# Normalised attention sums to SBUF, and a new order of loads and steps on every engine

### Which function is being tuned?

```python
def reference(x, ctx, Wq, bq, Wk, bk, Wv, bv, Wo, bo, kernel, scale):   # x, ctx: 16 x 128 x 1024, f32
    # 32 query heads, 8 key/value heads, head size 32
    q = layernorm(x) @ Wq + bq
    k, v = ctx @ Wk + bk, ctx @ Wv + bv
    w = softmax(einsum('bhgqd,bhkd->bhgqk', q, k) / sqrt(32))
    x = x + einsum('bhgqk,bhkd->bhgqd', w, v) @ Wo + bo
    h = layernorm(x)
    h = concatenate([h[..., :819], -4 * h[..., 819:]])
    return x + scale * (h @ kernel)        # kernel: 1024 x 1024 of zeros and ones
```

### What does the change do?

`y_norm` writes the normalised sums to a new SBUF buffer `yn` and no longer back to `bank_y`; `y_out` and `y_lo` read them there, and `attend` and the last transposes wait for `yn_ready` instead of `y_ready`. In the loads, x row 0 comes second and x row 1 behind chunk 1, the constants behind chunk 2, and wo chunks are mixed among the wq chunks. Chunk 0 is taken by TensorE in two steps, keys before the transposes of x row 0 and values after. The low splits are shared out anew: VectorE makes 15 of the 25 (before 5), GpSimd 10 (before 20). The filler becomes 19 and 22 transposes (before 20 and 16). The orders of all four engines' steps are written anew. The diff:

```diff
--- before.py
+++ after.py
@@ -37,11 +37,11 @@
 
 KVX_CUT = TOK + KV
 RAW_CHUNKS = (
-    [("kvx", 0, 0, KVX_CUT), ("kvx", 0, KVX_CUT, KVX)] + [("kvx", k, 0, KVX) for k in range(1, KC)]
-    + [("wq", m) for m in range(J * G)] + [("wo", m) for m in range(J * G)]
+    ("kvx", 0, 0, KVX_CUT), ("kvx", 0, KVX_CUT, KVX), ("kvx", 1, 0, KVX), ("kvx", 2, 0, KVX),
+    ("kvx", 3, 0, KVX), ("kvx", 4, 0, KVX), ("kvx", 5, 0, KVX), ("kvx", 6, 0, KVX), ("kvx", 7, 0, KVX),
+    ("wq", 0), ("wq", 1), ("wo", 0), ("wq", 2), ("wq", 3), ("wq", 4), ("wq", 5), ("wo", 1), ("wo", 2),
+    ("wq", 6), ("wo", 3), ("wq", 7), ("wo", 4), ("wo", 5), ("wo", 6), ("wo", 7),
 )
-C_WQ = RAW_CHUNKS.index(("wq", 0))
-C_WO = RAW_CHUNKS.index(("wo", 0))
 RAW = 7
 WQN = 3
 
@@ -54,70 +54,69 @@
 PARTS = tuple((b, j, h) for j in range(J) for b in range(NB) for h in range(2))
 FFN_COLS = (((0, HALF), (HALF, D)), ((0, HALF), (HALF, D - P), (D - P, D)))
 FFN_FIRST = (0, len(FFN_COLS[0]))
-N_WARM = 20
+N_WARM = 19
 C16 = UQ // HD
 
 LOADS = (
-    ("raw", 0), ("raw", 1), ("raw", 2), ("x", 0), ("raw", 3), ("raw", 4), ("raw", 5), ("x", 1), ("raw", 6),
-    ("raw", 7), ("raw", 8), ("raw", 9), ("raw", 10), ("raw", 11), ("raw", 12), ("raw", 13), ("const", 0),
-    ("raw", 14), ("raw", 15), ("raw", 16), ("raw", 17), ("raw", 18), ("raw", 19), ("raw", 20), ("raw", 21),
-    ("raw", 22), ("raw", 23), ("raw", 24), ("bo", 0),
+    ("raw", 0), ("x", 0), ("raw", 1), ("raw", 2), ("x", 1), ("raw", 3), ("const", 0), ("raw", 4), ("raw", 5),
+    ("raw", 6), ("raw", 7), ("raw", 8), ("raw", 9), ("raw", 10), ("raw", 11), ("raw", 12), ("raw", 13),
+    ("raw", 14), ("raw", 15), ("raw", 16), ("raw", 17), ("raw", 18), ("bo", 0), ("raw", 19), ("raw", 20),
+    ("raw", 21), ("raw", 22), ("raw", 23), ("raw", 24),
 )
 
 POOL_STEPS = (
-    ("split_lo", 2), ("inv_std", 0), ("split_lo", 4), ("split_lo", 5), ("inv_std", 1), ("split_lo", 7),
-    ("split_lo", 8), ("split_lo", 9), ("split_lo", 10), ("split_lo", 11), ("split_lo", 12), ("split_lo", 13),
-    ("split_lo", 14), ("split_lo", 15), ("split_lo", 16), ("split_lo", 17), ("split_lo", 18), ("split_lo", 19),
-    ("split_lo", 20), ("load_ffn",), ("add_bo", 0), ("add_bo", 1), ("split_lo", 21), ("split_lo", 22),
-    ("split_lo", 23), ("inv_std", 2), ("inv_std", 3),
+    ("inv_std", 0), ("split_lo", 2), ("inv_std", 1), ("split_lo", 14), ("split_lo", 16), ("split_lo", 17),
+    ("split_lo", 18), ("split_lo", 20), ("split_lo", 21), ("add_bo", 0), ("load_ffn",), ("split_lo", 22),
+    ("add_bo", 1), ("split_lo", 23), ("split_lo", 24), ("inv_std", 2), ("inv_std", 3),
 )
 
 ACT_STEPS = (
-    ("split_hi", 0), ("split_hi", 1), ("split_hi", 2), ("split_hi", 3), ("split_hi", 4), ("split_hi", 5),
-    ("xt_out", 0, 0), ("split_hi", 6), ("split_hi", 7), ("xt_out", 0, 1), ("split_hi", 8), ("split_hi", 9),
-    ("xt_out", 1, 0), ("split_hi", 10), ("xt_out", 1, 1), ("split_hi", 11), ("k_out", 0), ("k_out", 1),
-    ("split_hi", 12), ("q_out", 0), ("q_out", 1), ("split_hi", 13), ("split_hi", 14), ("q_out", 2),
-    ("exps", 0, 0), ("exps", 0, 1), ("q_out", 3), ("split_hi", 15), ("q_out", 4), ("split_hi", 16),
-    ("split_hi", 17), ("split_hi", 18), ("q_out", 5), ("y_out", 0), ("exps", 1, 0), ("exps", 1, 1),
-    ("q_out", 6), ("split_hi", 19), ("split_hi", 20), ("q_out", 7), ("exps", 2, 0), ("exps", 2, 1),
-    ("y_out", 1), ("split_hi", 21), ("split_hi", 22), ("split_hi", 23), ("y_out", 2), ("split_hi", 24),
-    ("exps", 3, 0), ("exps", 3, 1), ("scale_ffn",), ("y_out", 3), ("x2t_out", 0, 0), ("x2t_out", 0, 1),
+    ("split_hi", 0), ("split_hi", 1), ("split_hi", 2), ("xt_out", 0, 0), ("xt_out", 0, 1), ("split_hi", 3),
+    ("split_hi", 4), ("split_hi", 5), ("xt_out", 1, 0), ("split_hi", 6), ("split_hi", 7), ("xt_out", 1, 1),
+    ("split_hi", 8), ("split_hi", 9), ("split_hi", 10), ("split_hi", 11), ("k_out", 0), ("k_out", 1),
+    ("split_hi", 12), ("q_out", 0), ("split_hi", 13), ("q_out", 1), ("split_hi", 14), ("split_hi", 15),
+    ("split_hi", 16), ("q_out", 2), ("exps", 0, 0), ("exps", 0, 1), ("q_out", 3), ("split_hi", 17),
+    ("split_hi", 18), ("split_hi", 19), ("split_hi", 20), ("q_out", 4), ("exps", 1, 0), ("exps", 1, 1),
+    ("y_out", 0), ("q_out", 5), ("split_hi", 21), ("q_out", 6), ("split_hi", 22), ("split_hi", 23),
+    ("exps", 2, 0), ("exps", 2, 1), ("y_out", 1), ("q_out", 7), ("split_hi", 24), ("exps", 3, 0),
+    ("exps", 3, 1), ("y_out", 2), ("scale_ffn",), ("y_out", 3), ("x2t_out", 0, 0), ("x2t_out", 0, 1),
     ("x2t_out", 1, 0), ("x2t_out", 1, 1),
 )
 
 DVE_STEPS = (
-    ("split_lo", 0), ("split_lo", 1), ("x_stats", 0), ("split_lo", 3), ("x_norm", 0), ("make_masks",),
-    ("x_stats", 1), ("split_lo", 6), ("x_norm", 1), ("xt_out", 0, 0), ("xt_out", 0, 1), ("xt_out", 1, 0),
-    ("xt_out", 1, 1), ("v_out", 0), ("v_out", 1), ("key_max", 0, 0), ("key_max", 0, 1), ("spread_max", 0),
-    ("totals", 0), ("inverse", 0), ("key_max", 1, 0), ("key_max", 1, 1), ("y_norm", 0), ("spread_max", 1),
-    ("y_lo", 0), ("key_max", 2, 0), ("key_max", 2, 1), ("totals", 1), ("spread_max", 2), ("inverse", 1),
-    ("y_norm", 1), ("y_lo", 1), ("key_max", 3, 0), ("key_max", 3, 1), ("totals", 2), ("x2_add", 0),
-    ("inverse", 2), ("y_norm", 2), ("spread_max", 3), ("x2_add", 1), ("y_lo", 2), ("split_lo", 24),
-    ("x2_add", 2), ("totals", 3), ("inverse", 3), ("y_norm", 3), ("y_lo", 3), ("x2_add", 3), ("x2_add", 4),
-    ("x2_stats", 0, 0), ("make_scale",), ("x2_add", 5), ("x2_stats", 0, 1), ("x2_var", 0), 
-    ("x2_norm", 0), ("x2_add", 6), ("x2_stats", 1, 0), ("x2t_out", 0, 0), ("x2t_out", 0, 1), ("x2_add", 7),
-    ("x2_stats", 1, 1), ("x2_var", 1), ("x2_norm", 1), ("x2t_out", 1, 0), ("ffn_out", 0, 0), ("x2t_out", 1, 1),
-    ("ffn_out", 0, 1), ("ffn_out", 1, 0), ("ffn_out", 1, 1), ("ffn_out", 1, 2),
+    ("split_lo", 0), ("x_stats", 0), ("x_norm", 0), ("split_lo", 1), ("xt_out", 0, 0), ("x_stats", 1),
+    ("split_lo", 3), ("x_norm", 1), ("split_lo", 4), ("xt_out", 0, 1), ("split_lo", 5), ("split_lo", 6),
+    ("make_masks",), ("xt_out", 1, 0), ("split_lo", 7), ("split_lo", 8), ("xt_out", 1, 1), ("split_lo", 9),
+    ("v_out", 0), ("split_lo", 10), ("split_lo", 11), ("v_out", 1), ("split_lo", 12), ("split_lo", 13),
+    ("make_scale",), ("key_max", 0, 0), ("key_max", 0, 1), ("spread_max", 0), ("split_lo", 15), ("totals", 0),
+    ("key_max", 1, 0), ("key_max", 1, 1), ("spread_max", 1), ("inverse", 0), ("y_norm", 0), ("split_lo", 19),
+    ("y_lo", 0), ("totals", 1), ("key_max", 2, 0), ("key_max", 2, 1), ("spread_max", 2), ("inverse", 1),
+    ("y_norm", 1), ("y_lo", 1), ("totals", 2), ("key_max", 3, 0), ("key_max", 3, 1), ("x2_add", 0),
+    ("spread_max", 3), ("inverse", 2), ("y_norm", 2), ("x2_add", 1), ("x2_add", 2), ("y_lo", 2), ("totals", 3),
+    ("inverse", 3), ("y_norm", 3), ("y_lo", 3), ("x2_add", 3), ("x2_add", 4), ("x2_stats", 0, 0),
+    ("x2_add", 5), ("x2_stats", 0, 1), ("x2_var", 0), ("x2_norm", 0), ("x2_add", 6), ("x2_stats", 1, 0),
+    ("x2t_out", 0, 0), ("x2_add", 7), ("x2t_out", 0, 1), ("x2_stats", 1, 1), ("x2_var", 1), ("x2_norm", 1),
+    ("x2t_out", 1, 0), ("x2t_out", 1, 1), ("ffn_out", 0, 0), ("ffn_out", 0, 1), ("ffn_out", 1, 0),
+    ("ffn_out", 1, 1), ("ffn_out", 1, 2),
 )
 
 PE_STEPS = (
-    ("kv_chunk", 0), ("keep_warm", 16), ("kv_chunk", 1), ("kv_chunk", 2),
-    ("transpose_x", 0, 0), ("transpose_x", 0, 1), ("kv_chunk", 3), ("kv_chunk", 4), ("kv_chunk", 5),
-    ("transpose_x", 1, 0), ("transpose_x", 1, 1), ("kv_chunk", 6), ("kv_chunk", 7), ("q_head", 0, 0, 8),
+    ("kv_keys", 0), ("keep_warm", 22), ("transpose_x", 0, 0), ("transpose_x", 0, 1), ("kv_values", 0),
+    ("kv_chunk", 1), ("kv_chunk", 2), ("transpose_x", 1, 0), ("kv_chunk", 3), ("transpose_x", 1, 1),
+    ("kv_chunk", 4), ("kv_chunk", 5), ("kv_chunk", 6), ("kv_chunk", 7), ("q_head", 0, 0, 8),
     ("q_head", 1, 0, 8), ("q_head", 2, 0, 2), ("scores", 0), ("q_head", 2, 2, 8), ("q_head", 3, 0, 2),
-    ("turn_max", 0), ("q_head", 3, 2, 7), ("add_max", 0), ("q_head", 3, 7, 8), ("q_head", 4, 0, 3),
-    ("attend", 0, 0), ("attend", 0, 1), ("q_head", 4, 3, 4), ("scores", 1), ("q_head", 4, 4, 8),
-    ("q_head", 5, 0, 6), ("turn_max", 1), ("q_head", 5, 6, 8), ("q_head", 6, 0, 3), ("add_max", 1),
-    ("q_head", 6, 3, 8), ("q_head", 7, 0, 1), ("scores", 2), ("q_head", 7, 1, 3), ("attend", 1, 0),
-    ("attend", 1, 1), ("q_head", 7, 3, 4), ("project", 0, 0, 1), ("turn_max", 2), ("q_head", 7, 4, 8),
-    ("add_max", 2), ("project", 0, 1, 2), ("scores", 3), ("attend", 2, 0), ("project", 0, 2, 3),
-    ("attend", 2, 1), ("project", 0, 3, 4), ("project", 1, 0, 3), ("turn_max", 3), ("project", 1, 3, 4),
-    ("project", 2, 0, 2), ("add_max", 3), ("project", 2, 2, 4), ("attend", 3, 0), ("attend", 3, 1),
+    ("turn_max", 0), ("q_head", 3, 2, 7), ("add_max", 0), ("q_head", 3, 7, 8), ("q_head", 4, 0, 2),
+    ("attend", 0, 0), ("attend", 0, 1), ("scores", 1), ("q_head", 4, 2, 8), ("q_head", 5, 0, 2),
```

(56 more changed lines are left out.)

### What does the profiler show before the change?

The page is one execution under the profiler, slowest core; times in us unless marked ns, Lnnn a source line. Parts: engine busy times, 40 slices in busy tenths (PEclk is TensorE's granted clock), DMA queues, the critical chain, the costliest instruction groups (busy, mean ns, idle before and its releaser), DMA issues.

```text
span 108.5 us, 1856 instructions; the slowest of 8 cores (106.7 to 108.5 us)
## 1 busy us (share of the span) xinstructions
PE 100.2 (92%) x744; PEld 78.1 (72%) x744; DVE 59.6 (55%) x103; ACT 44.3 (41%) x58; POOL 55.5 (51%) x39
## 2 busy tenths in 40 slices
PE   4997699599999999999999599999999999999991
PEld 4996598499998976998767345865778886464470
DVE  0215676942207704983387666897765676746131
ACT  4320846783740574298902980069320004031000
POOL 4006499999988445379998999940000020200000
PEclk9999999999999999999999859999999999999999
DMA  2999999999997624233770598000000000002222
GB/s 77 199 274 287 349 323 315 337 344 338 325 299 233 205 69 148 59 140 119 190 275 2 140 379 248 11 0 0 6 0 0 0 0 0 0 0 99 100 97 97
DMA packets 5944, 16.51 MB, mean 152 GB/s; under 512 B 560, under 2 KB 1072, under 8 KB 5936
## 3 DMA queue, kind: packets, MB, share of 16 engines
q1 hardware_dynamic: 4896, 14.29, 41.3%
q0 software_dynamic: 1040, 2.10, 6.4%
HBM read 14.29 MB, written 1.05 MB: 141 GB/s over the span
## 4 chain that ended last, share of the span: by engine, by line
PE 75%; DMA 8%; POOL 5%; DVE 4%; SPq 2%; ACT 2%; issue 2%
PE s_all L734 12%; PE bank_a L636 11%; PE bank_b L703 10%; PE bank_a L703 10%; PE bank_b L636 10%; DMA raw<-kvx 8%; PE bank_y L684 5%; PE s_all L654 5%; POOL kvx_s L266 4%; PE bank_d L687 2%; DVE xn L446 2%; PE s_all L670 2%; SPq L290 2%; PE s_all L611 1%; PE s_all L600 1%
## 5 line engine op out<-in xcount | busy, mean ns | idle before, releaser
L266 POOL TENSOR_TENSOR wq_s<-raw,wq_s 128x1024 fp32r<-128x1024 f32 x8 | 19.1, 2398 | 7.7 <-ACT wq_s L345 7.7
L266 POOL TENSOR_TENSOR wo_s<-raw,wo_s 128x1024 fp32r<-128x1024 f32 x7 | 16.5, 2384 | 0.0
L467 DVE TRANSPOSE_TENSOR_REDUCE block_max<-s_all 128x32 f32<-128x1024 f32 x8 | 9.5, 1223 | 9.6 <-PE s_all L654 9.6
L316 POOL TENSOR_TENSOR rstd<-ve,minus_half 128x1 f32<-128x1 f32 x4 | 2.9, 734 | 22.4 <-DVE ve L436 22.4
L266 POOL TENSOR_TENSOR kvx_s<-raw,kvx_s 128x768 fp32r<-128x768 f32 x5 | 10.1, 2035 | 7.4 <-ACT kvx_s L345 7.3
L734 PE MATMUL s_all<-ffn_s,xnt 128*128 128x512 f16 (+1 forms) x64 | 13.5, 366 | 0.0
L636 PE MATMUL bank_b<-xt,wq_s 128*128 128x256 f32 x96 | 13.4, 288 | 0.0
L636 PE MATMUL bank_a<-xt,wq_s 128*128 128x256 f32 x96 | 13.2, 287 | 0.0
L636 PEld LDWEIGHTS bank_a<-xt,wq_s 128*128 128x128 f32 x96 | 12.0, 191 | 1.3 <-issue 1.3
L703 PE MATMUL bank_a<-wo_s,y_s 128*128 128x512 f32 x48 | 12.9, 403 | 0.0
L636 PEld LDWEIGHTS bank_b<-xt,wq_s 128*128 128x128 f32 x96 | 12.1, 191 | 1.0 <-issue 1.0
(11 more groups left out here) (82 smaller groups left out, 139.1 us busy)
## 6 DMA issues: line engine op xcount, KB each, us to landing
raw<-wq SPq DMA_DIRECT2D x8, 512.0 KB, 8.3
raw<-wo SPq DMA_DIRECT2D x8, 512.0 KB, 4.5
raw<-kvx SPq DMA_DIRECT2D x7, 384.0 KB, 9.3
ffn_s<-ffn_w POOLq DMA_DIRECT2D x1, 2048.0 KB, 9.8
x_s<-x SPq DMA_DIRECT2D x2, 512.0 KB, 8.6
out<-x_s SPq DMA_DIRECT2D x3, 256.0 KB, 2.1
bo_s<-bo SPq DMA_DIRECT2D x1, 512.0 KB, 5.8
raw<-kvx SPq DMA_DIRECT2D x1, 256.0 KB, 3.3
```

Source lines behind the costliest of these rows:

```text
L266: engine.tensor_tensor(raw_part(i, LO), raw_whole(i), raw_part(i, HI).bitcast(F32), ALU.subtract).then_inc(done, 1)
L316: pool.tensor_tensor(rstd[i % NB][:, :], ve[:, :], minus_half[:, :], ALU.pow).then_inc(ln_rstd, 1)
L467: dve.tensor_reduce(block_max[:, 2 * h:2 * h + 2, HI, :], s_all[:, 2 * h:2 * h + 2, :].rearrange("p u (c s) -> p u c s", s=HD), AX, ALU.ma ...
```

### How fast was the old version?

| what | value |
| --- | --- |
| time, median of 3 runs | 111.29 us (110.85 to 111.57) |
| the profiled execution's time | 110.26 us |
| its span, slowest core (7) | 108.5 us |
| spans of cores 0 to 7 | 107.5, 106.7, 107.1, 107.1, 106.9, 107.3, 107.3, 108.5 us |
| granted clock of cores 0 to 7 | 1.000, 1.000, 0.983, 1.000, 0.998, 1.000, 1.000, 0.984 |
| busy: PE, DVE, ACT, POOL | 100.2, 59.6, 44.3, 55.5 us |
| chain of waits by engine | PE 75%, DMA 8%, POOL 5%, DVE 4%, SP queue 2%, ACT 2%, issue 2% |
| HBM read and written | 14.29 MB, 1.05 MB |

### Did it help?

Slower: a run takes 6.3% more time than it did.

The changed kernel takes 117.53 us (median of 4 runs, 116.79 to 118.25) against 111.07 us before: the ratio is 1.063, with a 95% interval of 1.048 to 1.078. It is 6.5 us slower. The profiled execution took 116.97 us; its spans are 113.4 to 115.2 us, and all eight cores show a granted clock of 0.94 to 0.97, where six of eight had shown 0.998 or more. Medians and ratios here leave out executions in a slower state, those over 1.5% above the fastest of their kernel or with one half of the chip disturbed at a lower clock; they are 124.77 us with the buffer alone, 108.02 and 108.33 us with GpSimd waiting in front, 116.36 us with the load moved, and three of the kernel before.

A forecast was written before the change was run, and what follows sets the result against it. TensorE was taken to bound the kernel, so gains could come only where it idles or is slow: 1.1 + 1.25 + 0.4 = 2.75 us off 111.29 gives 108.5 us, range 106.8 to 111.2.

The forecast's parts named there:

- The SBUF buffer "gives nothing by itself": Sums in SBUF free their bank one ScalarE and one VectorE step sooner; no chain wait on it, so nothing gained.
- The front: Before the query heads: x earlier removes a 1.21 us gap; heads from 25.41 to about 24.3 us, gaining 1.1 us.
- The terms behind that point: From chunk 2 at 14 us: six chunks of twice 0.72 us, 1.2 us of transposes, heads at about 24.3 us.
- The middle: At scores(3): attend(2) ahead of it removes the 1.25 us wait; 0.4 us of some 1.7 us clock loss counted.
- The strongest way to the other side: VectorE's fifteen splits delay maxima and totals, ctx chunks eat front's gain: four 1 us waits, 112.5 us; slower had 0.11.
- The sum: Whole kernel: front 1.1, middle 1.25 and 0.4 make 2.75 us off 111.29, or 108.5 us.

### Why was the prediction wrong?

The prediction was 108.5 us (106.8 to 111.2); the kernel takes 117.53 us, 6% slower than before. The step that failed is the one that put the SBUF buffer at nothing.

The main cause is one instruction. VectorE normalises the attention sums unit by unit and then subtracts their rounded high part from them, which gives the low part. With the normalised sums in SBUF, the subtraction that makes the low part of unit 1 reads both inputs from SBUF while GpSimd works there, and it takes 10.24 us instead of 0.69 us. TensorE stands still for 8.2 us, and its clock falls to half: the next twelve projection matmuls take 5.3 us instead of 2.8. With the new orders kept and nothing added but a wait of GpSimd for that low part, behind the issue of its load, the subtraction took 0.69 us and the kernel 106.96 us, 3.3% faster than before. With the buffer alone in the old kernel it took 10.24 us, and the kernel 120.51 us.

- **The SBUF buffer "gives nothing by itself".** This step failed, in both directions. It was judged only as the freeing of a bank, by who waits for the bank. What an instruction reads was left out: beside GpSimd's run the subtraction took 0.69 us with one input in the bank and 10.24 us with both in SBUF. And in the new orders the buffer is worth something once the hold is gone: with the sums back in the bank the kernel took 112.79 us, 5.8 us more than with the buffer and the added wait, and its trace shows three waits of the attention sums for the bank, 5.0 us together. In the old orders, where no attention sums waited for the bank, the buffer with the same added wait gave 111.61 us against 110.55: there it gained nothing, as forecast.
- **The front, 1.1 us to be gained.** It missed. The query heads start at 24.1 to 25.6 us on the eight cores (median 24.9 us), before at 24.8 to 25.8 us (median 25.4 us): 0.4 us, and nothing on the slowest core. The forecast had TensorE reach context chunk 2 at 14 us; on the slowest core it came to it at 15.63 us, behind a wait of 1.97 us for x row 0, a low split of 2.03 us that takes 0.42 us undisturbed, and half clock. The terms behind that point held: six chunks of twice 0.72 us and transposes of 1.2 us are 9.84 us, and the heads came 9.82 us later. (Added to the 14 us they give 23.8 us; the 24.3 us of the forecast was a slip.)
- **The middle, 1.25 us and 0.4 us.** The wait of the last unit's scores for the exponentials is gone, as forecast: they start right behind the attention sums. But what comes next, the projection, waits 8.2 us.
- **The strongest way to the other side, 112.5 us.** It named VectorE's fifteen low splits, running late. The sign was that of the result, the mechanism was not: with these fifteen splits and the added wait the kernel takes 106.96 us. (Its 112.5 us are 108.5 and four waits of 1 us; with the front's gain lost as well, as it says, they would be 113.6.)
- **The sum.** Without the hold it was of the right size: 2.75 us were forecast, and the kernel with the added wait is 110.59 - 106.96 = 3.6 us faster. Its terms were not: in that kernel's profile the heads start 1.3 us earlier in the median core (24.1 us) but at 27.4 us on the slowest, and from there to the first matmul of the last product the median core takes 61.8 us against 64.3, 2.5 us less where the middle's two gains came to 1.65. Which waits make up the rest was not taken apart.

The trace of before had a sign that VectorE can be held beside GpSimd, and the prediction used it for the front only: the normalisation of x row 1 took 2.39 us, begun at 18.34 us, 0.01 us after a split of GpSimd. That of row 0, begun 0.09 us ahead of a split, took 0.81 us:
```profile
...
12.78 0.81 DVE L446 TENSOR_SCALAR xn<-x_s,mv,rstd 128x1024 f32<-128x1024 f32 x1
...
```

The price of the hold by the number of GpSimd instructions that ran before a gap: 0.69, 3.36, 5.64 and 10.24 us for 0, 1, 2 and 4. The Trainium skill, "SBUF — State Buffer", § Who interferes with whom, states that a VectorE instruction with two SBUF inputs contends with a GpSimd instruction that reads SBUF, and that the order of issue decides which of the two blocks. The runs agree where no load was issued just ahead: with the load moved behind GpSimd's run the low part, begun 0.85 us after GpSimd's split, took 2.08 us and had its turn at the end of that one instruction. They differ behind such an issue: there the low part began 0.44 us ahead of GpSimd's first instruction and yet was held over all four, and the measurement decides.

What stays open is why an issue of a load does that. With half the load ahead, it had landed 2.7 us before the last turn that was missed, so the transfer itself is not the reason; what GpSimd does otherwise after an issue, no run here shows.

### What carries over to other kernels?

Before an operand of a VectorE instruction is moved from a bank to SBUF, look at what GpSimd runs at that time: an instruction with both inputs in SBUF can wait for GpSimd's, and here, behind a load from GpSimd's own queue, for all of them up to the next gap. Where such an instruction is on the path, a wait that gives GpSimd one gap can cost less than the hold (here it turned 117.5 into 107.0 us); it delays GpSimd's later work, and in the old orders the buffer with this wait was 0.9% slower than no buffer. And a VectorE duration far above the others of its group, with the same shape, can be a wait inside the instruction, as it was here, which the list of waits shows only at its victim.

### What did the runs show of the hardware?

- A subtraction of 128 x 512 numbers in SBUF took 0.69 us alone, 2.08 us when it had its turn after one GpSimd instruction, and 10.24 us behind a run of four that followed the issue of a load. In its turn it held GpSimd as well: the next addition took 2.84 us instead of 2.40.
- The missed turns go with a load issued from GpSimd's queue ahead of the run (10.24 us with 2 MB, 10.12 us with 1 MB), and not with its flight. While the low part waited, GpSimd's addition took 2.33 us and its last two splits 4.62 us; with the gap in front and no low part waiting, they took 2.39 and 4.76 us.
- After its standstill TensorE was granted half of its clock: 0.50 over 66 to 71 us, 0.51 over 71 to 76 us, on the slowest core.
